# A transformer tower with two mixtures of experts: GpSimd adds cut into pieces, doubled rows moved to a DMA, slots that run on behind the last head, one root chain for two layer norms

**Profiler page.** How to read it: one execution, slowest core, us unless ns; L and a number is a source line. 1 busy time by engine, 2 the same in 40 slices (tenths; PEclk the granted TensorE clock), 3 DMA queues, 4 the chain that set the end, 5 groups by cost and what they waited for, 6 DMA issues and landing times.

```text
span 2634.0 us, 57937 instructions
## 1 busy us (share of the span) xinstructions
PE 2253.0 (86%) x16599; PEld 2003.8 (76%) x16615; DVE 1896.1 (72%) x8701; ACT 1677.9 (64%) x5240; POOL 1140.9 (43%) x1185
## 2 busy tenths in 40 slices
PE   5998887666666699999999999999999999999564
PEld 4887755455555588888888899999989899889463
DVE  5887666544443588888888887787889888888522
ACT  4777643222222577777777788888878788878253
POOL 6444100788887212222222234444436554554343
PEclk9999998777777899999999999999999999999787
DMA  2332200344444510000000155555447663763387
GB/s 80 103 102 84 81 22 4 73 74 73 73 73 73 113 37 26 26 26 27 26 26 26 35 155 155 151 152 155 135 118 231 201 171 104 218 204 111 100 262 215
DMA packets 282604, 271.28 MB, mean 103 GB/s; under 512 B 32796, under 2 KB 232058, under 8 KB 282289
## 3 DMA queue, kind: packets, MB, share of 16 engines
q1 hardware_dynamic: 231600, 195.90, 27.2%
q0 software_dynamic: 46080, 61.16, 10.1%
q10 hardware_dynamic: 4608, 10.52, 1.3%
HBM read 182.69 MB, written 86.84 MB: 102 GB/s over the span
## 4 chain that ended last, share of the span: by engine, by line
PE 51%; DVE 21%; POOL 13%; issue 8%; DMA 3%; SPq 2%; ACT 1%; DVEq 0%; POOLq 0%; ACTq 0%
POOL hbuf L815 7%; PE bank L2082 6%; PE bank L2169 6%; PE bank L2155 5%; PE bank L2090 5%; PE bank L2122 4%; PE bank L2130 3%; POOL xe L807 3%; PE bank L2081 3%; PE bank L2102 3%; PE bank L2103 3%; PE bank L2104 3%; DVE pr_place L1566 2%; DVE nmax L1548 2%; DVE pr_place L1556 2%
## 5 line engine op out<-in xcount | busy, mean ns | idle before, releaser
L855 POOL DMA_INDIRECT spread_rows<-kb,pos x256 | 249.3, 974 | 458.8 <-ACT pr_place L1068 322.7
L869 POOL DMA_INDIRECT zbuf<-pc,kb x232 | 233.3, 1005 | 265.0 <-DVE pc L1728 217.5
L1066 ACT ACTIVATE pr_place<-bank,nmax 128x128 f32<-128x128 f32 x512 | 188.4, 368 | 209.7 <-DVE nmax L1548 206.5
L2082 PE MATMUL bank<-xT,gT 128*128 128x256 f32 x1024 | 306.3, 381 | 0.0
L2090 PE MATMUL bank<-ident,pr_place 128*128 128x128 f32 x1536 | 254.4, 274 | 51.2 <-DVE pr_place L1566 50.6
L2090 PEld LDWEIGHTS bank<-ident,pr_place 128*128 128x128 f32 x1536 | 189.7, 141 | 136.8 <-DVE pr_place L1559 70.1
L1566 DVE COPY pr_place<-bank 128x384 f32<-128x384 f32 x512 | 280.9, 549 | 1.5 <-PE bank L2090 1.4
L2169 PE MATMUL bank<-wvo_part,x_part 128*128 128x512 f32 x768 | 267.7, 456 | 0.0
L1076 ACT ACTIVATE bank<-causal 128x384 f32<-128x384 f32 x512 | 253.3, 495 | 19.8 <-PE bank L2207 3.6
L1547 DVE TENSOR_REDUCE nmax<-bank 128x1 f32<-128x128 f32 x512 | 143.3, 280 | 170.2 <-PE bank L2082 166.5
L2155 PE MATMUL bank<-x_part,wqk_part 128*128 128x256 f32 x1536 | 245.4, 296 | 1.6 <-DVE x_part L1673 1.2
(11 more groups left out here) (335 smaller groups left out, 6189.9 us busy)
## 6 DMA issues: line engine op xcount, KB each, us to landing
pa<-bundle SPq DMA_DIRECT2D x186, 321.0 KB
wu_more<-bundle SPq DMA_DIRECT2D x62, 321.0 KB
junk<-zbuf SPq DMA_DIRECT2D x32, 512.0 KB
kb<-spread_rows SPq DMA_DIRECT2D x232, 65.0 KB
xrow<-xr SPq DMA_DIRECT2D x32, 320.0 KB, 2.4
hbuf<-h SPq DMA_DIRECT2D x32, 256.0 KB
hx<-hbuf SPq DMA_DIRECT2D x64, 128.0 KB
h3buf<-h SPq DMA_DIRECT2D x64, 128.0 KB
```

Source lines behind the costliest of these rows:

```text
L2082: pe.matmul(s2[:, P:3 * P], g[:, P:2 * P], xT3[:, p], start=False, stop=True, skip_group_check=True)\
```

**Starting point.**

| | us |
|---|---|
| median of 3 runs | 2633.6 |
| profiled execution, its own time | 2635.7 |
| its span | 2634.0 |
| TensorE busy | 2253.0 (86%) |
| VectorE busy | 1896.1 (72%) |
| ScalarE busy | 1677.9 (64%) |
| GpSimd busy | 1140.9 (43%) |

**Computes.**

```python
h = h + _L1_attn_ref(_layernorm(h), Wq, Wk, Wv, Wo, bo)     # 64 sequences, 8 heads, softmax
h = h + _L1_ffn_ref(_layernorm(h), gate_w, gate_b, w1, b1, w2, b2)

def _L1_ffn_ref(x, gate_w, gate_b, w1, b1, w2, b2):          # E = 8 experts, K = 2 of them for a token
    logits = jnp.einsum('bsh,he->bse', x, gate_w) + gate_b
    topk_vals, topk_idx = jax.lax.top_k(logits, K)
    topk_weights = jax.nn.softmax(topk_vals, axis=-1)
    ...
    h = jax.nn.relu(jnp.einsum('bsh,ehf->bsef', x, w1) + b1)
    expert_out = jnp.einsum('bsef,efh->bseh', h, w2) + b2
    return jnp.einsum('bseh,bse->bsh', expert_out, weights)
```

**Patch.** Six edits:

1. PORTS has five portions in place of four; 296 units in place of 288. 240 lie in the first three portions (NKA = 3), which run in the slots of heads; 8 more use the same ring of buffers (RING), 48 the ring that takes over buffers of the heads.
2. The slot loop of every engine runs on behind slot 512 (NI), with the head's work guarded by `n < NB` and the gate's by `gated`. The units of portion 3, whose groups were scattered before the last head ended, start at slot 514, beside the last group's gate, table and scatter; portion 4 (2 groups, 24 units) follows at slot 549. The rings' loads are issued from the slot at which LOADS puts them, four to seven slots ahead.
3. Results of groups 22 to 29 are placed at slots behind the last head (VectorE adds them ten slots after their loads); groups 30 and 31 come at the end.
4. The adds of GpSimd (`residual`, `add_rows`, `add_residual`) are made in pieces of 128 columns.
5. The second copy of the scattered rows is made by a DMA of SyncE's queue, not by GpSimd.
6. The inverse square root of every second sequence's layer norm (30 of 64) is computed in the same chain of 12 VectorE instructions as the gate's, with 6 columns in place of 4; its statistics move to slot (0, 4) of the pair of sequences before.

```diff
-PORTS = ((0, 13), (13, 21), (21, 26), (26, 32))
+PORTS = ((0, 14), (14, 22), (22, 27), (27, 30), (30, 32))
+NKA = 3
-END0, ER = UNIT0[NK - 1], 12
+END0, ER = UNIT0[NKA], 12
+RING = END0 + WR
 def place_steps():
-    steps, at = [], {}
+    steps, at, ends, slot = [], {}, [], 0
     for k, (g0, g1) in enumerate(PORTS):
-        lags = LAGS[k == NK - 1]
+        lags = LAGS[k >= NKA]
+        slot = max(slot, (g1 + 2) * 2 * H1)
         for r in range(NUNS[k] + lags[2]):
-            unit = [...]
-            slot = (g1 + 2) * 2 * H1 + r
-            if slot < NTOK // (2 * P) * H1:
-                at[slot] = len(steps)
-            steps.append(unit)
+            at[slot + r] = len(steps)
+            steps.append([...])
+        slot += NUNS[k] + lags[2]
+        ends.append(slot)
...
+        NI = -(-(STEP_END[-1] + 4) // (2 * H1))
+        INSIDE = min(c for u, c in STEP_AT.items() if u >= U + H1)
+        for t, u in SLOT_OF.items():
+            early = u - 4 if t < RING + WR else max(u - 4 - min(3, (t - RING - WR + 2) // 2), (PORTS[portion_of(t)][1] + 1) * 2 * H1 + H1 + 1)
+            LOADS.setdefault(early, []).append(t)
...
-        for k, (g0, g1) in enumerate(PORTS):
-            ended = (g1 + 2) * 2 * H1 + NUNS[k] + 2 + 6
+        for k, (g0, g1) in enumerate(PORTS[:-1]):
             for g in range(g0, g1):
-                if ended + 4 * (g - g0) + 3 < NB * H1:
-                    RESULT_AT[ended + 4 * (g - g0)] = g
+                RESULT_AT[STEP_END[k] + ((6 + 4 * (g - g0)) if k < NKA - 1 else (12 + 6 * (g - g0)))] = g
+        LATE = 10
...
+            def double(g):                                  # SyncE
+                sp.wait_ge(xn4_ready, g + 1)
+                sp.dma_start(xr4s[g % 2][:, 1, :, 0:C], xr4s[g % 2][:, 0, :, 0:C]).then_inc(twice, 16)
-            def double(g):                                  # GpSimd
-                ...
-                pool.tensor_copy(xr4[:, 1, :, 0:C], xr4[:, 0, :, 0:C]).then_inc(twice, 1)
...
-                pool.tensor_tensor(hb[:, p], hx[:, p], bo[:].unsqueeze(1).to_broadcast([P, 2, C]), ALU.add)\
-                    .then_inc(hb_ready, 1)
+                for j in range(2):
+                    ins = pool.tensor_tensor(hb[:, p, j], hx[:, p, j], bo[:], ALU.add)
+                ins.then_inc(hb_ready, 1)
...
-                pool.tensor_tensor(res[:, c % 2], zx[:, c % 2, :, 0:C], zx[:, c % 2, :, C:2 * C], ALU.add).then_inc(res_step, 1)
+                for j in range(TG):
+                    ins = pool.tensor_tensor(res[:, c % 2, j], zx[:, c % 2, j, 0:C], zx[:, c % 2, j, C:2 * C], ALU.add)
+                ins.then_inc(res_step, 1)
...
             def gate_root(k):
                 if k < ROOT:
-                    inv_sqrt(k, gate_steps["now"], mv4[:, :, 1], r4[:, 0], r4[:, 1], r4[:, 2])
+                    w = gate_steps["width"]                 # 6 where with_gate(2 * g + 4), else 4
+                    inv_sqrt(k, gate_steps["now"], mvs[:, 0:w, 1], roots6[:, 0, 0:w], roots6[:, 1, 0:w], roots6[:, 2, 0:w])
...
-                        if h == 0 and not (last and p == 1):
+                        if h == 0 and n + 1 < NB and not with_gate(n + 1):
                             prep_stats(n + 1, 1 - p, i + p)
+                        if (p, h) == (0, 4) and with_gate(n + 2):
+                            prep_stats(n + 2, 0, i + 1)
```

More of the change, by code:

```diff
@@ L53, in place_steps @@
 def place_steps():
-    steps, at = [], {}
+    steps, at, ends, slot = [], {}, [], 0
     for k, (g0, g1) in enumerate(PORTS):
-        lags = LAGS[k == NK - 1]
+        lags = LAGS[k >= NKA]
+        slot = max(slot, (g1 + 2) * 2 * H1)
         for r in range(NUNS[k] + lags[2]):
-            unit = [UNIT0[k] + r - d if 0 <= r - d < NUNS[k] else None for d in lags]
-            slot = (g1 + 2) * 2 * H1 + r
-            if slot < NTOK // (2 * P) * H1:
-                at[slot] = len(steps)
-            steps.append(unit)
-    return steps, at
+            at[slot + r] = len(steps)
+            steps.append([UNIT0[k] + r - d if 0 <= r - d < NUNS[k] else None for d in lags])
+        slot += NUNS[k] + lags[2]
+        ends.append(slot)
+    return steps, at, ends
 def first(i):
@@ L232, in lm_tower @@
         st3 = sb("st3", [P, 2, 6])
-        mv3 = sb("mv3", [P, 2, 2])
-        r3 = sb("r3", [P, 3, 2])
+        mvs = sb("mvs", [P, TG + 2, 2])
+        roots6 = sb("roots6", [P, 3, TG + 2])
+        mv4, mv3 = mvs[:, 0:TG], mvs[:, TG:TG + 2]
+        r4, r3 = roots6[:, :, 0:TG], roots6[:, :, TG:TG + 2]
         xn3 = sb("xn3", [P, 2, C])
@@ L258, in lm_tower @@
         st4 = sb("st4", [P, TG, 6])
-        mv4 = sb("mv4", [P, TG, 2])
-        r4 = sb("r4", [P, 3, TG])
         lg4 = sb("lg4", [P, TG, E1])
@@ L469, in lm_tower, with portion_of, gated @@
         out_done = [sem(f"out_done{p}") for p in range(2)]
+        BIAS_STEPS = 20
         NU = E0 // 4
-        BIAS_STEPS = 20
         NP = NG // 2
-        STEPS, STEP_AT = place_steps()
-        INSIDE = len(STEP_AT)
+        def portion_of(t):
+            return [k for k in range(NK) if UNIT0[k] <= t < UNIT0[k + 1]][0]
+        def gated(i):
+            return 0 <= i < NG
+        STEPS, STEP_AT, STEP_END = place_steps()
+        U = NB * H1
+        NI = -(-(STEP_END[-1] + 4) // (2 * H1))
+        INSIDE = min(c for u, c in STEP_AT.items() if u >= U + H1)
+        SLOT_OF = {STEPS[c][0]: u for u, c in STEP_AT.items() if STEPS[c][0] is not None}
+        LOADS = {}
+        for t, u in SLOT_OF.items():
+            early = u - 4 if t < RING + WR else max(u - 4 - min(3, (t - RING - WR + 2) // 2), (PORTS[portion_of(t)][1] + 1) * 2 * H1 + H1 + 1)
+            LOADS.setdefault(early, []).append(t)
+        assert UNIT0[NKA] % WR == 0 and SLOT_OF[RING] >= U + H1
         PER_TABLE = 11
@@ L644, in load_end @@
             def load_end(t):
-                j = t - END0
-                if j >= ER:
-                    sp.wait_ge(z_out[(t - ER) % YR], given(t - ER + 1, (t - ER) % YR))
[L648 to L652, removed]
+                k, q = portion_of(t), t - RING
+                j = t - UNIT0[k]
+                if q == 0:
+                    sp.wait_ge(head_mm, U)
+                if q >= ER:
+                    sp.wait_ge(z_out[(t - ER) % YR], given(t - ER + 1, (t - ER) % YR))
+                r = sp.value_load(unit_r[j:j + 1, k:k + 1], min_val=0, max_val=BASES[k] + AREAS[k] - UT)
+                sp.dma_start(xu_at(t), spread_rows[bass.ds(r, UT)]).then_inc(end_in[q % ER], 16)
+                if q % 2 == 0:
+                    if q < WR:
+                        sp.wait_ge(yu_ready, t - WR + 1)
+                    e = sp.value_load(unit_x[j:j + 1, k:k + 1], min_val=0, max_val=E1 - 1)
+                    sp.dma_start(wu_at(t), bundle[bass.ds(e, 1)].rearrange("a p c -> (a p) c")).then_inc(end_in[q % ER], 16)
             def turn_result(c):
@@ L670, in store_h @@
                 sp.dma_start(h3buf_b[bass.ds(n, 1)].rearrange("a p j c -> (a p) j c"), h3[:, n % 2]).then_inc(h3_out[n % 2], 16)
-            for u in range(NB * H1):
+            for u in range(NI * 2 * H1):
                 n, h = u // H1, u % H1
                 i, p = n // 2, n % 2
+                if (p, h) == (1, 0) and 1 <= i <= NG:
+                    double(i - 1)
                 if h == 1 and n + 2 < NB:
@@ L678, in _ @@
                     load_h2(n + 2, p)
-                if h == O_LAG and n >= 1:
+                if h == O_LAG and 1 <= n <= NB:
                     store_h(n - 1)
@@ L683, in _ @@
                 for k in range(NK):
-                    if (i, p, h) == (PORTS[k][1] + 1, 1, 4):
+                    if (i, p, h) == (PORTS[k][1] + 1, 1, 4 if k < NK - 1 else 0):
                         pad_regions(k)
-                if u + 4 in STEP_AT and STEPS[STEP_AT[u + 4]][0] is not None:
-                    load_unit(STEPS[STEP_AT[u + 4]][0])
+                for t in LOADS.get(u, ()):
+                    (load_unit if t < RING else load_end)(t)
                 if u in RESULT_AT:
                     turn_result(RESULT_AT[u])
[L690 to L701, removed]
             for c in range(PORTS[NK - 1][0], NG + 2):
@@ L876, in add_rows @@
                     pool.wait_ge(out_done[c % 2], 16 * (c // 2))
-                pool.tensor_tensor(res[:, c % 2], zx[:, c % 2, :, 0:C], zx[:, c % 2, :, C:2 * C], ALU.add).then_inc(res_step, 1)
+                for j in range(TG):
+                    ins = pool.tensor_tensor(res[:, c % 2, j], zx[:, c % 2, j, 0:C], zx[:, c % 2, j, C:2 * C], ALU.add)
+                ins.then_inc(res_step, 1)
             def add_residual(c):
                 pool.wait_ge(res_step, c + 1)
-                pool.tensor_tensor(res[:, c % 2], res[:, c % 2], h3x[:, c % 2], ALU.add).then_inc(res_ready, 1)
-            for u in range(NB * H1):
+                for j in range(TG):
+                    ins = pool.tensor_tensor(res[:, c % 2, j], res[:, c % 2, j], h3x[:, c % 2, j], ALU.add)
+                ins.then_inc(res_ready, 1)
```

(156 more changed lines are left out.)

46 lines of the change are left out of this document (9 added, 37 removed).

**Effect.** The edit hardly moved the run time (+0.49%).

The changed kernel took 2647.5 us (median of 8 runs, 2645.8 to 2652.2) against 2635.7 us of the kernel before beside it: ratio 1.0049, 95% interval 1.0038 to 1.0060. It is slower by 0.5%, where 45 us less were forecast.

What follows compares the result with a forecast made beforehand. DMA was taken to bound the part behind the last head, TensorE the head slots that a unit fills. Tail 38, units -7, root chains 8 and pieces 6 gave 45 us less: 2589 us, between 2562 and 2616.

Steps and rivals of the forecast that it cites:

- the part behind the last head: Stretch after the heads end, 168 us before: DMA floor and fewer results left at the end together save 38 us.
- Thirty root chains: In head slots: 30 chains of 12 VectorE instructions of 159 ns, 57 us, go; counted as 8 us gained.
- The floor that the forecast reckoned: Behind the heads: 56 units and ten results, some 36 MB, need about 140 us at 255 GB/s; gives 28 us.
- two groups' results, not six: At the end: fewer results left, so 34 us behind the last unit shrink to about 20, partly the same bytes.
- The row that the forecast read: Profile window behind the last head: TensorE busy 17.5 of the first 50 us, DMA at only 116 GB/s.
- Units in the slots of heads: In or at the edge of the head slots: eight units more at 0.83 us each cost 7 us.
- Shorter pieces on GpSimd: Where GpSimd adds results: shorter pieces hold VectorE's 128x128 instruction (794 ns) up less, 6 us gained.
- 31 us for them: Forecast gain of the new portions, slots running on behind the last head, and results placed there: 31 us, to 2601 us.
- The rival that the forecast named: 64 slots behind the last head keep 3.5 us each, chained by waits, ending near 2694 us; slower had chance 0.04.

**Why the prediction was wrong.**

The main cause of the slowdown is the root chain that the gate and every second sequence's layer norm share, with the statistics that moved for it. Put alone into the kernel before, it made it 0.77% slower (interval 0.59% to 0.94%), 20 us; taken alone out of the changed kernel, it brought the ratio from 1.0049 to 0.9989, some 16 us. The forecast had it as a gain of 8 us. Of the 57 us between forecast (45 us faster) and outcome (12 us slower), 28 lie in this step and 18 in the part behind the last head.

- The step that failed: "Thirty root chains ..., 57 us of VectorE, go ...; where a unit fills the slot TensorE is the limit and they bring nothing, so I count 8 us". It priced the instructions that leave and not the place to which the rest goes. The instructions left slots 1 to 3 of the second sequence, where the chain of waits is TensorE alone. In the kernel before it runs there without a step of VectorE from `1112.22 0.52 PE bank L2090 x3` to `1126.48 0.45 PE bank L2082 x2`. Those slots took 3.24, 3.06 and 1.87 us with the instructions, and 3.25, 3.06 and 1.87 us without. The statistics moved to slot 4 of the first sequence, at the head of a stretch of some 7.3 us, up to the gate's first root steps, in which the chain is VectorE alone. There 0.93 us of VectorE work costs 0.93 us a pair: slot 4 went from 2.46 to 3.39 us, the pair from 42.84 to 43.80. With the statistics behind `finish` (the VectorE step that closes the sequence before) and not ahead of it, slot 4 got its 0.93 us back and slots 5 and 6 took 0.67 of them; the kernel was no faster (1.0049).
- The 57 us were too many as well: 360 instructions fewer took 19 us off VectorE's busy time with the chain alone (1877.4 us, before 1896.1), some 0.05 us for each and not the 0.159 us of the row that it was priced by. And these 19 us brought nothing.
- Where a unit fills the slot, the loss nearly vanishes (55.89 and 56.06 us a pair, before and after), since TensorE is the limit there: in 1750:1800 it is busy for 50.00 of 50 us. That part of the reasoning held, for losses as for gains.
- The part behind the last head was to give 38 us and gave 20 (166.7 us before, 146.3 after). The floor that the forecast reckoned, 36 MB at 255 GB/s or 140 us for all of this part, nearly held: the changed kernel moved 36.3 MB there in 146.3 us, 248 GB/s on the mean. Against the 168 us before, that floor gave 28 us. The forecast then took 10 us more because two groups' results, not six, are left at the end, though the bytes of all ten were in the 36 MB already; these 10 us were counted twice. Where the 20 us lie: the time behind the last unit shrank by 15 us (14 were counted), and the flow of the units ahead of it by 5 only. Before, 56 units took 98 us once they ran, 1.75 us each, behind 37 us without an output; after, the same 56, with eight results between them, take 130 us, 2.3 us each.
- The bytes are not a hard limit there. SyncE's queue issues almost without a pause: 1.1 us for a load with its register load, three loads for two units, eight results between them where before three ran among the units, and 9.5 us of padding stores at a stretch. Two gaps of 10.3 and 9.0 us in the units' outputs follow that padding and the start of the last portion. Two register instructions less in each of 72 loads, 20 us of this queue, shortened the flow from 130.0 to 123.5 us, at 272 GB/s in place of 259. So the queue is a part of the limit. What the rest is (the wait for outputs that free row buffers, DMA engines busy for 0.93 of the first 50 us, the two gaps) was not taken apart, and stays open.
- The Trainium skill, "Perfetto Trace Analysis", section "What 'DMA-bound' means", names the issuing engine's sequencer beside the DMA engines as a limit of its own; the run with the shorter loads shows such a limit, by 6.5 of 130 us, though what it shortened were the queue's register instructions and not its DMA issues.
- The row that the forecast read as the first 50 us behind the last head, with TensorE busy for 17.5 of them, begins 17 us ahead of that head's last product. From there on TensorE was busy for 7.5 of 36 us: more emptiness than was read, and so no reason for the smaller gain.
- Units in the slots of heads: eight more at 0.83 us were counted, 7 us. Six more of the 512 slots have a unit step (244, not 238), at 0.82 us each ((55.89 - 42.84) / 16), 5 us. This term held; with portions and slots alone the heads took 5.9 us longer.
- Shorter pieces on GpSimd were to give 6 us. With whole adds put back into the changed kernel the ratio stayed (1.0046 and 1.0049). Four pieces in a row take 1.84 us where the whole add took 1.30 us, and VectorE mostly gets in only ahead of the last of them, as the last section shows.
- The doubling of the rows by a DMA has no term in the forecast. With the root chains separate, undoing the pieces and this doubling together made the kernel about 7 us faster (0.9989 to 0.9964); which of the two cost it was not tried.

With the portions and the slots behind the last head alone the kernel is 9 us faster than before (0.9964), where the forecast had 31 us for them; the shared chain turned the whole into a loss. The rival that the forecast named, slots behind the last head at 3.5 us each, did not come: the 56 units took 130 us there, 2.3 us each.

**What to carry to other kernels.**

Before work is moved on an engine, the chain of waits has to be read at both ends: at the place that it leaves (here TensorE alone, so nothing was won) and at the place where it arrives (here VectorE alone, so all of it was paid). Busy time saved over the span says nothing of either. Where several flows are put side by side, the queue that issues for most of them has a pace of its own, counted in issues, beside that of the bytes (here worth 6.5 of 130 us). And a floor reckoned from all the bytes of a stretch already holds every part of it: what one part saves is not added on top.

**What the runs showed of the hardware that was not expected.**

A run of short GpSimd instructions keeps a VectorE instruction waiting as long as one long one, or longer. From the timeline of the changed kernel (start, us, what):

```profile
2431.55 2.49 DVE L1554 TENSOR_SCALAR pr_place<-pr_place,rinv 128x128 f32<-128x128 f32 x1
...
2431.84 1.69 POOL L892 TENSOR_TENSOR pc<-pc 128x128 f32<-128x128 f32 x4
...
2433.50 0.85 POOL L871 TENSOR_TENSOR hb<-hx,bo 128x128 f32<-128x128 f32 x2
...
2433.96 0.55 DVE L1557 TENSOR_SCALAR pr_place<-pr_place,rinv 128x256 f32<-128x256 f32 x1
```

The VectorE instruction, whose like takes 0.28 us in slots where GpSimd is idle, stands through four pieces of one add and the first of the next, 2.49 us, though GpSimd's instructions are 0.46 us long. It ends 0.1 us behind the first of the two L871 pieces, while the second still runs: it got in ahead of the last piece of the run. Of 21 such instructions in this trace that met a run of four or six pieces and took over 0.3 us, 15 ended like this, just behind the last piece but one. So four pieces hold VectorE for about three of them, 1.3 to 1.4 us, no less than the whole add of 1.30 us, and where the next add's pieces follow at once they hold it on. Why VectorE gets in at that place is not shown. Of all VectorE's TENSOR_SCALAR instructions from 900 us on, the longest took 2.16 to 2.17 us in each of the four kernels with whole adds, and 2.49 to 2.88 us in the four with pieces.

The Trainium skill, "SBUF — State Buffer", section "SBUF: two separate sides", says that the two engines share a pair of ports under an exclusive lock that is held for a whole instruction; the trace agrees that VectorE is blocked and not merely slowed, but here the block outlasts a single GpSimd instruction.
